# Orthogonal filter: one column class of four of the first two pivots' updates read out by ScalarE and subtracted by GpSimd

## The edit

For p < 2 the update of class 3 is read by ScalarE, which copies it from PSUM to an SBUF buffer (`zt`, two halves that are used in turn), and GpSimd then subtracts that copy from the matrix. VectorE keeps classes 0 to 2. A new semaphore `pooled` counts GpSimd's subtractions: ScalarE waits for it before it fills a half again, GpSimd before its next clearing, and TensorE before it reads what was updated.

```diff
--- before.py
+++ after.py
@@ -319,7 +319,7 @@
                     yield s, ("G", g, p, n + 1), "act"
                 if p < 2:
                     for c in range(CL):
-                        yield s, ("U", g, p, n, c), "dve"
+                        yield s, ("U", g, p, n, c), "act" if c == CL - 1 else "dve"
                 else:
                     if p == 2:
                         yield s, ("U", g, p, n), "dve"
@@ -389,6 +389,7 @@
         consts_in, x_in = s_.sem("consts_in"), [s_.sem("x_in0"), s_.sem("x_in1")]
         tap_in = [s_.sem("tap_in_v"), s_.sem("tap_in_h")]
         z_sent = [s_.sem("z_sent0"), s_.sem("z_sent1")]
+        pooled = s_.sem("pooled")
         gram9_ps, gram9_out, trace_ps, ridged = (s_.sem(n) for n in ("gram9_ps", "gram9_out", "trace_ps", "ridged"))
         filled, act_out, dve_out = s_.sem("filled"), s_.sem("act_out"), s_.sem("dve_out")
         x_ps, x_read, x_clear = s_.sem("x_ps"), s_.sem("x_read"), s_.sem("x_clear")
@@ -409,6 +410,10 @@
 
         def wait_filled(eng, key):
             eng.wait_ge(filled, FILL[key] + 1)
+
+        def pooled_upto(g, p):
+
+            return NCH * sum(1 for u in UNIT.values() if X_ORDER[u] <= X_ORDER[g, p] and u[1] < 2)
 
         def wait_read(eng, *keys):
 
@@ -526,6 +531,8 @@
                     pe.wait_ge(prepared, CL * (X_ORDER[g, p] + 1))
                     if p == 3:
                         wait_read(pe, *stage_fills(g, 2))
+                    elif p:
+                        pe.wait_ge(pooled, pooled_upto(g, p - 1))
                 for f in range(FI)[freqs(n)]:
                     for c in range(CL):
                         b = block_of(c, p)
@@ -678,8 +686,19 @@
             for g, p in GU:
                 for n in range(NCH):
                     wait_filled(pool, ("G", g, p, n))
+                    so_far = NCH * sum(1 for u in UNIT.values() if X_ORDER[u] < X_ORDER[g, p] and u[1] < 2) + (n if p < 2 else 0)
+                    if so_far:
+                        pool.wait_ge(pooled, so_far)
                     for c in range(CL):
                         pool.memset(mat(g, c, block_of(c, p), slice(P, NW), freqs(n)), 0.0).then_inc(zeroed, 1)
+                    if p < 2:
+                        c, f = CL - 1, freqs(n)
+                        w = f.stop - f.start
+                        wait_read(pool, ("U", g, p, n, c))
+                        pool.wait_ge(zeroed, CL * (NCH * X_ORDER[g, p] + n + 1))
+                        m = A[g % 2][:, FI * c + f.start:FI * c + f.stop, :]
+                        pool.tensor_tensor(m, m, zt[:, n % 2, 0:w * NW].rearrange("q (f n) -> q f n", n=NW),
+                                           ALU.subtract).then_inc(pooled, 1)
 
         @block.scalar
         def _(act):
@@ -724,6 +743,18 @@
                             prepare(*now, n - 1)
                         if key[2] == 2:
                             copy_last_rows(key[1], n)
+                    elif kind == "U":
+                        _, g_, p_, n_, c_ = key
+                        k_ = pooled_upto(g_, p_) - NCH + n_
+                        if k_ >= 2:
+                            act.wait_ge(pooled, k_ - 1)
+                        if n_ < 2:
+                            sent = CL * sum(1 for h_ in range(NGRP) if slot_of(h_, NP_ - 1) + 1 < s)
+                            act.wait_ge(z_sent[n_ % 2], 64 * (sent + 1))
+                        f = freqs(n_)
+                        w = f.stop - f.start
+                        act.activation(zt[:, n_ % 2, 0:w * NW].rearrange("q (f n) -> q f n", n=NW), wide(key, n=w),
+                                       ACT.Copy).then_inc(act_out, 1)
                     elif kind in "VH":
                         dst, src = v_dst(key, CHUNK_BUF[key[:3]])
                         act.activation(dst, src, ACT.Copy).then_inc(act_out, 1)
```

## The computation

```python
vfft = jnp.fft.rfft2(weight, s=(n, n), norm='ortho')
vfft = jnp.transpose(vfft, (2, 3, 0, 1))
vH = jnp.conj(jnp.swapaxes(vfft, -1, -2))
wfft = vH @ vfft
eps = jnp.mean(jnp.diagonal(wfft, axis1=-2, axis2=-1), axis=-1) * perturb_ratio
wfft = wfft + eps[..., None, None] * jnp.eye(m, dtype=wfft.dtype)
ortho = I - 2.0 * (vfft @ jnp.linalg.solve(wfft, vH))
...
zfft = W @ xfft
```

## The kernel as it stood

| | |
|---|---|
| time, median of 3 (lowest to highest) | 4913.43 us (4911.83 to 4914.63) |
| profiled execution: its own time, its span | 4895.37 us, 4893.6 us |
| busy over the span: PE, DVE, ACT, POOL | 3739.6, 3059.7, 1626.8, 1117.2 us |
| the stretch from 360 to 1520 us (the filter's pivots) | 1160 us |
| busy in it: PE, DVE, ACT, POOL | 810.7, 907.0, 354.1, 91.9 us |

### Its profile

How to read it: one execution, slowest core, us unless ns; L and a number is a source line. 1 busy time by engine, 2 the same in 40 slices (tenths; PEclk the granted TensorE clock), 3 DMA queues, 4 the chain that set the end, 5 groups by cost and what they waited for, 6 DMA issues and landing times. The chain is left out here.

```text
span 4893.6 us, 105584 instructions
## 1 busy us (share of the span) xinstructions
PE 3739.6 (76%) x40048; PEld 2344.9 (48%) x40048; DVE 3059.7 (63%) x7758; ACT 1626.8 (33%) x2734; POOL 1117.2 (23%) x1743
## 2 busy tenths in 40 slices
PE   6883786787767697778787868777787872999994
PEld 5882585676656543443535343433535351333331
DVE  3258859757696416676675866676666754555555
ACT  2131423242232302324232324333242321555552
POOL 2000101000010012322223241423223243444442
PEclk9886676676766698889898989888898975999997
DMA  3210010010100130000000000000000001422223
GB/s 145 61 15 2 3 20 2 4 19 7 16 3 22 46 109 18 13 6 5 10 7 13 5 14 5 14 5 13 5 5 12 6 13 45 120 85 84 84 84 127
DMA packets 221298, 155.62 MB, mean 32 GB/s; under 512 B 166460, under 2 KB 187723, under 8 KB 219892
## 3 DMA queue, kind: packets, MB, share of 16 engines
q1 hardware_dynamic: 196664, 113.55, 8.8%
q0 software_dynamic: 20736, 27.45, 1.8%
q10 hardware_dynamic: 3456, 8.39, 0.5%
HBM read 102.15 MB, written 47.70 MB: 31 GB/s over the span
## 5 line engine op out<-in xcount | busy, mean ns | idle before, releaser
L2400 DVE TENSOR_TENSOR moe_hid<-moe_act,moe_ps 114x512 f32<-114x512 f32 x432 | 296.9, 688 | 336.5 <-ACT moe_act L2361 325.1
L1694 ACT ACTIVATE attn_probs<-attn_ps 128x1024 f32<-128x1024 f32 x320 | 300.4, 939 | 503.4 <-PE attn_ps L1378 501.3
L1378 PE MATMUL attn_ps<-attn_q2BD,attn_qk 64*128 64x512 f32 (+1 forms) x1280 | 346.6, 618 | 118.7 <-DVE halves L1951 76.1
L682 POOL MEMSET halves<- 32x48 f32 (+1 forms) x800 | 104.4, 131 | 1446.0 <-PE orth_ps L533 1412.9
L2301 PE MATMUL moe_ps<-moe_xT,moe_W 64*114 64x512 f32 x1728 | 414.7, 611 | 1.4 <-ACT moe_xT L2350 1.4
L1365 PE MATMUL attn_ps<-halves,attn_qk 64*128 64x512 f32 (+1 forms) x1280 | 355.2, 644 | 28.6 <-DVE halves L1939 18.6
L2418 POOL DMA_INDIRECT returned<-moe_y,moe_reply x288 | 275.7, 957 | 434.8 <-DVE moe_y L2389 342.9
L1285 POOL TENSOR_TENSOR attn_probs<-attn_probs,halves 128x512 f32<-128x512 f32 x128 | 148.6, 1168 | 897.6 <-ACT attn_probs L1694 897.1
L1271 POOL DMA_INDIRECT sent<-attn_parcel,attn_place_i x288 | 295.3, 1025 | 128.2 <-issue 82.7
L2361 ACT ACTIVATE moe_act<-moe_ps 114x512 f32<-114x512 f32 x432 | 258.0, 597 | 144.3 <-PE moe_ps L2301 135.5
L602 PE MATMUL orth_ps<-orth_tap,orth_Wt 32*128 32x58 f32 x5120 | 231.4, 348 | 75.1 <-DVE orth_E L797 32.4
(11 more groups left out here) (299 smaller groups left out, 7548.0 us busy)
## 6 DMA issues: line engine op xcount, KB each, us to landing
moe_W<-w SPq DMA_DIRECT2D x72, 342.0 KB
moe_W<-w SPq DMA_DIRECT2D x72, 171.0 KB
moe_x<-sent SPq DMA_DIRECT2D x72, 130.0 KB
sum_got<-returned SPq DMA_DIRECT2D x16, 512.0 KB, 4.8
dft_tab<-dft SPq DMA_DIRECT2D x1, 4640.0 KB, 21.2
spectrum<-dft_spec SPq DMA_DIRECT2D x5, 928.0 KB, 3.6
orth_E<-spectrum SPq DMA_DIRECT2D x20, 232.0 KB, 4.5
halves<-idft SPq DMA_DIRECT2D x8, 580.0 KB
```

What stands on the lines that cost most here:

```text
L1378: last = pe.matmul(pair_banks("score", n)[:, r, late * 2 * P:4 * P], tile_of(q, 1, j)[half], q2BD[half, (TILES2 * q + t) % 2, late:2, :, : ...
L1694: act.activation(probs[:, u % RP, :, late:2].rearrange("p b i h t -> p b (i h t)"), pair_banks("score", u)[:, :, late * 2 * P:4 * P], ACT.Exp,
L2400: dve.tensor_tensor(hid[:, j % 2, c, :], act1[:, c % 3, :], ps[0:EHC, 2 * (c % 3) + 1, :], ALU.mult).then_inc(S["hid_done"], 1)
```

## A guess before measuring

VectorE was taken to set the pace where the change acts. 42 us off the eight pivots beside an elimination, less 8 for waits, plus 2 in the first group, made 36 us: 4877 us, range 4862 to 4899 us.

## Timing with the edit

The kernel needs nearly the same time, 0.47% more.

The changed kernel took 4931.1 us (median, 4920.8 to 4944.1) against 4907.7 us for the kernel before (4896.5 to 4914.6), six executions each: a ratio of 1.0047, 95% interval 1.0027 to 1.0068. The forecast was 4877 us. The profiled execution took 4920.8 us.

What follows compares the result with a forecast made beforehand.

Steps and rivals of the forecast that it cites:

- that VectorE keeps its own pace while GpSimd subtracts: Pivots beside an elimination: a 512-wide GpSimd subtraction took 1.54 us beside VectorE, which kept its own 0.69 us.
- Read-outs taken off: Eight pivots beside an elimination: one VectorE read-out of four goes, 5.3 us a pivot, 42 us off the path.
- Waits for TensorE to refill the PSUM banks: About 1 us a pivot, 8 us, taken back for next updates not yet filled and longer hand-overs at pivot ends.
- The first group: Its two pivots, 40 read-outs back to back in 21.77 us: a gain of some 1 us a pivot, 2 us.
- GpSimd's chain: Clearing, copy and subtraction for each chunk, put at about 2 us a chunk in the first group's two pivots.
- The strongest rival of the prediction: GpSimd's clearing, copy and subtraction become the pace, 0.7 us more for each of 100 chunks: 4983 us; slower had 0.06.

## Afterwards

### Why the prediction was wrong

The prediction took a quarter of the read-outs off VectorE as a gain of 42 us, gave back 8 us for waits and 2 us the other way for the first group, and forecast 4877 us. The kernel became 0.47% slower (0.27 to 0.68%), 4931.1 against 4907.7 us. The direction was wrong.

**The step that failed: that VectorE keeps its own pace while GpSimd subtracts.** This is the main cause, and the largest part of the miss: 24.5 of the 60 us between the forecast gain of 36 us and the measured loss of 23.5. GpSimd's subtraction of 1.10 us from SBUF and VectorE's 16-column copies, small scalings and two-input subtractions, all from SBUF to SBUF, exclude each other; whichever comes second waits until the other is nearly done. The copies and scalings of the elimination grew from 157 ns to as much as 1.02 us and from 230 ns to 1.13 us, ending 0.03 us after GpSimd's, and some of its subtractions by 0.9 us; in the eight pivots beside an elimination this is 24.5 us, and 27 us in a second trace of the changed kernel. In turn 8 of GpSimd's 90 full-width subtractions, begun behind such a VectorE subtraction, took up to 1.45 us. VectorE's read-outs, which have one input in PSUM, were not held: 184 of them overlapped a subtraction, with 0.13 us of extra time in all. Nor were its reciprocals of one column: some 50 overlapped one, and none of them took over 0.17 us. With the subtraction replaced by two clearings that together take as long but read nothing, the kernel took 0.9989 (0.9971 to 1.0006) of the time before against 1.0041 (1.0021 to 1.0060) for the changed one in the same series: 0.5% less by the ratios, 15 us by the medians, and 14 and 19 us in the eight pivots against the two traces of the changed kernel. A third of the holds was still there, as the clearings hold copies and scalings too. With the subtraction cut to a clearing of 16 columns the scalings and copies were back at 227 and 157 ns and the eight pivots 23.4 us shorter than before the change.

The Trainium skill states this as a rule: in "SBUF — State Buffer", section "SBUF: two separate sides", the port pair that VectorE and GpSimd share is an exclusive lock, taken by VectorE's instructions in a two-port mode, or with two SBUF inputs (only against a GpSimd instruction that reads SBUF), and by GpSimd's. The traces agree as far as they reach: subtractions with two SBUF inputs were held by GpSimd's subtraction and not by a wide clearing, copies and scalings by both, and PSUM read-outs by neither. In which mode the copies and scalings ran, no trace here shows.

The trace before did hold the warning. In attention, a two-input GpSimd instruction of 512 columns took 1.09 us as a rule and 1.54 us in the row that the prediction used, where VectorE had started an instruction with two SBUF inputs 0.10 us earlier. I read from it that VectorE kept its 0.69 us and priced only GpSimd's delay. But VectorE had come first there: an instruction that waits for one that started earlier tells that the two exclude each other, and then the question is who comes first how often.

**Read-outs taken off: right mechanism, slightly too large.** 42 us were forecast for the eight pivots, 38.7 us were measured.

**Waits for TensorE to refill the PSUM banks: right, somewhat too small.** 8 us were forecast for the eight; 10.8 us of idle time before read-outs came, mainly one wait of 1.44 us in six of the pivots and 0.64 us in two, and 1.7 us more at the pivots' ends, together 12.5 us.

**The first group: wrong sign.** Forecast was a gain of 2 us; its two pivots got 6.6 us longer. I had counted GpSimd's chain as about 2 us a chunk. It is 2.50 us, because the clearing of a chunk stood behind the subtraction of the one before and VectorE's read-out behind the clearing. With the clearings put one chunk ahead, 4.8 us came back, and a chunk took 2.27 us as before the change: there TensorE's updates (1.02 us) and two read-outs (2 x 0.54 us) set the pace with the hand-overs between them, whatever happens to the fourth.

**The sum in the parts touched:** -38.7 + 24.5 + 12.5 + 6.6 = +4.9 us where -36 were forecast. That accounts for 41 of the 60 us. The strongest rival of the prediction, GpSimd's chain as the pace, was true in the first group alone.

**What stays open: 7 to 19 us of the loss.** The filter's pivots were cut into 19 intervals, at each start of VectorE's copy of new blocks to invert; ten of them hold the read-outs of which a quarter was moved. The two traces of the changed kernel have these ten at +4.9 and +9.6 us, while the medians of the two series stand 23.5 and 16.7 us above the kernel before. GpSimd's subtraction alone does not account for it: with that cut to a clearing of 16 columns the ten intervals were 22 us shorter than before, the kernel only 0.15% faster (0.37% faster to 0.07% slower), which is 7 us. So the forecast would have been missed without the holds too. TensorE's 25 added waits are not the cause by themselves; alone they gave 1.0001 (0.9986 to 1.0016). The nine intervals without moved read-outs took 732 and 733 us in the kernel before, 742 us with the added waits, and 734 to 757 us in kernels with moved read-outs. The four longest of them move with TensorE's granted clock: together 516 us at a mean of 0.73 of full speed in one trace, 538 us at 0.67 in another. The part behind the last of the 19, which the change does not touch, differs between traces as well: 3281 and 3287 us in the kernel before, 3288 and 3306 us in the changed one. Over whole launches the mean granted clock was not lower with the change: 0.823 over ten executions, against 0.821 over 31 of the kernel before in the same series. TensorE is granted either of two levels, 1.2 and 2.4 GHz, and it may be that moving work shifts which parts fall on which; whether it does that or only single traces scatter was not settled.

### To carry to other kernels

Work moved from VectorE to GpSimd was free here while VectorE worked out of PSUM with one SBUF input, or on one-column reciprocals. Before moving it, list what VectorE does beside it and price each copy, scaling and two-input instruction from SBUF to SBUF at up to the full length of GpSimd's. In the trace before, a GpSimd instruction that sometimes takes longer beside VectorE (1.54 instead of 1.09 us) is the mark of this exclusion, whichever of the two lost there. And an engine that is busy all the time need not be the pace: ask how many of its steps the next fill really waits for, here two of four.

### What the runs showed of the hardware

- A 16-column VectorE copy, 0.16 us, took up to 1.02 us, and a 10-column scaling, 0.23 us, took 1.12 us, beside a GpSimd subtraction of 1.10 us. VectorE's read-outs from PSUM in the same place kept their 583 ns.
- A wide clearing by GpSimd (128 x 512, 0.53 us) holds VectorE's scaling as well (0.58 us instead of 0.23). The narrow ones of 32 x 48, 0.13 us, of the kernel before lengthened little: 39 scalings and 36 copies overlapped one, and together were 0.10 us longer. That is no sign that narrow ones are exempt: a held copy ended 0.03 us after GpSimd's instruction, and copies that started with 0.11 us or less of a subtraction left were not longer either, so 0.13 us can hardly show.
- One-column VectorE reciprocals beside a GpSimd subtraction kept their 0.16 us; a held two-input subtraction of 352 columns ended 0.39 us after GpSimd's, where it takes 0.53 us alone.
